# Turning normalised tokens by DMA transposes instead of TensorE transposes, in a linear-attention and channel-mix block

## The diff under test

SyncE issues eight transposing DMAs per group, from the normalised group `xn_tm` straight into `XF`, two groups ahead of TensorE's use. TensorE's transposes and VectorE's copies are gone, with their semaphores `pe_t` and `dv_xt`; who waited for them waits for the DMAs' semaphores `d_t0` to `d_t3`.

```diff
     def tensor(pe):
-        def x_transposes(gg):
-            pe.wait_ge(sem["dv_xn"], gg + 1)
-            if gg > 0:
-                pe.wait_ge(sem["dv_xt"], gg)
-            for c in range(NCH):
-                cs = slice(c * 128, (c + 1) * 128)
-                t = pe.transpose(PB[7][:, cs], xn_tm[gg % 3][:, cs], ident)
-            t.then_inc(sem["pe_t"], 1)
...
         for gg in range(GPT, NGG):
-            pe.wait_ge(sem["dv_xt"], gg + 1)
+            pe.wait_ge(sem["d_t%d" % (gg % 4)], 16 * NCH * (gg // 4 + 1))
             for h in range(2):
                 k_half(gg, h)
                 v_half(gg, h)
-                if h == 0 and gg + 1 < NGG:
-                    x_transposes(gg + 1)
             kv(gg - 1)
...
     # VectorE, apply(gg)
             if gg >= 3:
-                dve.wait_ge(sem["pe_t"], gg - 2)
+                dve.wait_ge(sem["d_t%d" % ((gg - 3) % 4)], 16 * NCH * ((gg - 3) // 4 + 1))
...
-        def x_evacuate(gg):
-            ti, col = gg // GPT, 16 + 128 * (gg % GPT)
-            dve.wait_ge(sem["pe_t"], gg + 1)
-            if gg % GPT == 0 and ti >= 2:
-                dve.wait_ge(sem["pe_v"], 2 * GPT * (ti - 1))
-                dve.wait_ge(sem["d_xn%d" % (ti % 2)], 16 * (ti // 2))
-            dve.tensor_copy(XF[ti % 2][:, :, col:col + 128],
-                            PB[7][:, :]).then_inc(sem["dv_xt"], 1)
...
     # SyncE
+        def transpose_x(gg):
+            ti, col = gg // GPT, 16 + 128 * (gg % GPT)
+            sp.wait_ge(sem["dv_xn"], gg + 1)
+            if gg % GPT == 0 and ti >= 2:
+                sp.wait_ge(sem["pe_v"], 2 * GPT * (ti - 1))
+                sp.wait_ge(sem["d_xn%d" % (ti % 2)], 16 * (ti // 2))
+            for c in range(NCH):
+                sp.dma_start(XF[ti % 2][:, c, col:col + 128],
+                             xn_tm[gg % 3][:, c * 128:(c + 1) * 128],
+                             transpose=True).then_inc(sem["d_t%d" % (gg % 4)], 16)
...
+        for gg in range(2):
+            transpose_x(gg)
         for gg in range(NGG):
             if gg + 4 < NGG:
                 load_x(gg + 4)
+            if gg + 2 < NGG:
+                transpose_x(gg + 2)
             if gg % GPT == GPT - 1:
                 ti = gg // GPT
                 s, i, q = ti // NT, ti % NT, ti % 2
-                sp.wait_ge(sem["dv_xt"], gg + 1)
+                for g in range(4):
+                    sp.wait_ge(sem["d_t%d" % g], 16 * NCH * (ti + 1))
                 sp.dma_start(xnT_h[s, :, :, i * TT:(i + 1) * TT],
                              XF[q][:, :, 16:528]).then_inc(sem["d_xn%d" % q], 16)
```

More of the change, by code:

```diff
@@ L15 @@
 SEM_NAMES = [
-    "d_id", "d_mu", "d_bcm", "d_bo", "d_wk0", "d_wk1", "d_wv0", "d_wv1", "d_wt", "d_x0", "d_x1", "d_x2", "d_x3", "d_xn0", "d_xn1",
+    "d_id", "d_mu", "d_bcm", "d_bo", "d_wk0", "d_wk1", "d_wv0", "d_wv1", "d_wt", "d_x0", "d_x1", "d_x2", "d_x3", "d_xn0", "d_xn1", "d_t0", "d_t1", "d_t2", "d_t3",
     "d_xf0", "d_xf1", "d_r0", "d_r1", "d_r2", "d_y0", "d_y1", "d_y2",
-    "pe_t", "pe_k", "pe_v", "pe_kv",
+    "pe_k", "pe_v", "pe_kv",
     "pe_kvt", "pe_p", "pe_q", "pe_den", "pe_kf", "pe_bc", "pe_r", "pe_vf", "pe_at",
-    "dv_init", "dv_mean", "dv_tmp", "dv_nv", "dv_nmr", "dv_xn", "dv_xt",
+    "dv_init", "dv_mean", "dv_tmp", "dv_nv", "dv_nmr", "dv_xn",
     "dv_kmin", "dv_kf", "dv_ext", "dv_pad", "dv_mr", "dv_mk", "dv_kvt", "dv_p",
@@ L174, in tensor @@
         pe.wait_ge(sem["d_id"], 16)
-        x_transposes(0)
         for h in range(2):
@@ L180, in tensor @@
                 if h == 0:
-                    pe.wait_ge(sem["dv_xt"], gg + 1)
+                    pe.wait_ge(sem["d_t%d" % (gg % 4)], 16 * NCH)
                 k_half(gg, h)
-                if h == 0 and gg + 1 < GPT:
-                    x_transposes(gg + 1)
         for h in range(2):
@@ L188, in tensor @@
                 v_half(gg, h)
-                if h == 0 and gg == 3:
-                    x_transposes(GPT)
                 if h == 1 and gg > 0:
@@ L208, in tensor @@
                 pe.wait_ge(sem["dv_ext"], s + 1)
-                if ti == 0:
-                    pe.wait_ge(sem["dv_xt"], NGG)
-                else:
+                if ti > 0:
                     pe.wait_ge(sem["dv_qn"], NCH * ti)
@@ L417, in vector @@
             apply(gg)
-            x_evacuate(gg)
         for h in range(2):
@@ L424, in vector @@
                     apply(3)
-                    x_evacuate(3)
                 if h == 1 and gg == 0:
@@ L431, in vector @@
                 k_feature(gg, h)
-        x_evacuate(4)
         apply(5)
@@ L442, in vector @@
             k_feature(gg, 0)
-            if gg + 1 < NGG:
-                x_evacuate(gg + 1)
             if gg + 2 < NGG:
```

## The program it belongs to

```python
def reference(x, wq, wk, wv, wo, bo, W_r, W_k, W_v, mu_r, mu_k):
    xn = layernorm(x)                                   # over the 1024 channels
    # linear attention, 16 heads of 64
    qf, kf = elu(xn @ wq.T) + 1, elu(xn @ wk.T) + 1     # per head
    v = xn @ wv.T
    kv = einsum('bhsd,bhse->bhde', kf, v)               # over all 4096 tokens
    denom = sum(qf * sum(kf, tokens), -1) + 1e-6
    attn = (qf @ kv / denom) @ wo.T + bo
    # channel mix
    xp = xn shifted by one token
    xr, xk = mu_r * xn + (1 - mu_r) * xp, mu_k * xn + (1 - mu_k) * xp
    ffn = sigmoid(xr @ W_r) * (square(relu(xk @ W_k)) @ W_v)
    return x + attn + ffn
```

## The kernel as it stood

| | us |
|---|---|
| three runs | 1753.19, 1755.24, 1756.9 |
| the profiled execution, own time | 1758.88 |
| its span (slowest core; cores from 1749.6) | 1757.3 |
| PE busy in the span | 1688.4 (96%) |
| VectorE busy | 1128.5 (64%) |
| ScalarE busy | 798.4 (45%) |
| DMA queue of SyncE, share of 16 engines' span | 23.4% |

### One profiled run, no edit

The page is one execution under the profiler, slowest core; times in us unless marked ns, Lnnn a source line. Parts: engine busy times, 40 slices in busy tenths (PEclk is TensorE's granted clock), DMA queues, the critical chain, the costliest instruction groups (busy, mean ns, idle before and its releaser), DMA issues.

```text
span 1757.3 us, 26741 instructions; the slowest of 8 cores (1749.6 to 1757.3 us)
## 1 busy us (share of the span) xinstructions
PE 1688.4 (96%) x8329; PEld 777.1 (44%) x8496; DVE 1128.5 (64%) x1766; ACT 798.4 (45%) x1426; POOL 168.0 (10%) x82
## 2 busy tenths in 40 slices
PE   2899999999997999999999999999999999999998
PEld 1455555455553444444444444444444444444444
DVE  2455555655556676676767667676676766767663
ACT  2566666566663534434344343434434344343440
POOL 0000000000001020111201112011110211102010
PEclk9999999999998999999999999999999999999999
DMA  9355464553322031221302213021221312213111
GB/s 166 87 133 144 122 157 119 129 148 97 109 85 97 1 121 36 86 73 50 120 35 88 71 50 120 33 90 49 73 85 61 97 49 73 84 59 99 49 48 61
DMA packets 76090, 151.69 MB, mean 86 GB/s; under 512 B 4128, under 2 KB 51232, under 8 KB 75952
## 3 DMA queue, kind: packets, MB, share of 16 engines
q1 hardware_dynamic: 61392, 135.29, 23.4%
q0 software_dynamic: 14560, 14.68, 6.1%
HBM read 114.30 MB, written 50.33 MB: 94 GB/s over the span
## 4 chain that ended last, share of the span: by engine, by line
PE 92%; DVE 2%; issue 2%; DMA 2%; ACT 1%; DVEq 0%; ACTq 0%; SPq 0%; POOLq 0%
PE B L229 13%; PE B L299 13%; PE B L287 13%; PE B L309 13%; PE B L253 12%; PE B L156 11%; PE B L141 11%; PE B L241 2%; PE B L261 2%; PE B L127 2%; PE B L168 2%; DMA WT_wk<-wk 2%; DVE aT L363 1%; ACT eT L561 0%; DVE B L498 0%
## 5 line engine op out<-in xcount | busy, mean ns | idle before, releaser
L679 POOL TENSOR_TENSOR xb<-xb,bo_bc 128x1024 f32<-128x1024 f32 x64 | 155.4, 2428 | 1202.4 <-DMA xb<-x 1024.3
L141 PE MATMUL B<-WT_wk,XF 128*128 128x512 bf16 x995 | 244.7, 386 | 22.5 <-DMA WT_wk<-wk 14.2
L655 ACT ACTIVATE th<-B 128x512 f32<-128x512 f32 x128 | 76.4, 597 | 409.9 <-PE B L287 251.5
L156 PE MATMUL B<-WT_wv,XF 128*128 128x512 bf16 x994 | 239.2, 379 | 3.5 <-DVE kf_tm L371 1.9
L299 PE MATMUL B<-WT_wvf,k_act 128*128 128x512 bf16 x1004 | 240.0, 379 | 1.1
L287 PE MATMUL B<-WT_wr,xr 128*128 128x512 bf16 x1004 | 239.7, 379 | 1.3 <-issue 0.3
L253 PE MATMUL B<-xk,WT_wkf 128*128 128x512 bf16 x1000 | 230.7, 379 | 1.7 <-issue 0.6
L229 PE MATMUL B<-XF,WT_wq 128*128 128x512 bf16 x1002 | 224.0, 381 | 1.3 <-issue 0.2
L517 DVE SCALAR_TENSOR_TENSOR th<-th,B 128x512 f32<-128x512 f32 x128 | 87.9, 687 | 166.3 <-PE B L299 166.1
L628 ACT ACTIVATE eT<-aT 128x512 f32<-128x512 f32 x128 | 80.2, 630 | 194.5 <-DVE aT L489 194.5
L371 DVE SCALAR_TENSOR_TENSOR kf_tm<-B,eT 128x512 bf16<-128x512 f32 x128 | 88.5, 692 | 122.1 <-ACT eT L561 122.1
(11 more groups left out here) (72 smaller groups left out, 1863.7 us busy)
## 6 DMA issues: line engine op xcount, KB each, us to landing
x_tm<-x SPq DMA_DIRECT2D x64, 512.0 KB, 4.4
xb<-x SPq DMA_DIRECT2D x64, 512.0 KB, 3.5
y<-xb SPq DMA_DIRECT2D x64, 512.0 KB, 2.7
xnt<-XF SPq DMA_DIRECT2D x16, 1024.0 KB, 8.0
XF<-xnt SPq DMA_DIRECT2D x14, 1056.0 KB, 7.4
WT_wk<-wk POOLq DMA_DIRECT2D x2, 1024.0 KB, 31.4
WT_wv<-wv POOLq DMA_DIRECT2D x2, 1024.0 KB, 47.5
WT_wq<-wq POOLq DMA_DIRECT2D x2, 1024.0 KB, 11.9
```

Source lines behind the costliest of these rows:

```text
L141: m = pe.matmul(PS[b][:, :], XF[q][:, c, ts], WT["wk"][:, c, HS[h]], start=(c == 0), stop=(c == NCH - 1))
L156: m = pe.matmul(PS[b][:, :], XF[q][:, c, ts], WT["wv"][:, c, HS[h]], start=(c == 0), stop=(c == NCH - 1))
L679: gp.tensor_tensor(xb[ga % 3], xb[ga % 3], bo_bc, ALU.add).then_inc(sem["gp_xb"], 1)
```

## On the chip

New time over old: 1.1518, so slower.

The change made the kernel slower: 2024.09 us against 1755.2 us, a ratio of 1.1518 (95% interval 1.149 to 1.1547), some 269 us. The medians count every run, while the ratios, and times given for single runs, leave out those in which the cores of one die showed a lower clock and took longer, here one of 2193.34 us. The profiled execution took 2021.63 us, its slowest core spans 2020.1 us.

The account below looks back on a forecast made before the run. The prediction took TensorE to bound the first part: 1755 us, less 29 us for the transposes leaving it, plus 8 us given back, made 1734 us. The range was 1720 to 1950 us.

Parts of the forecast that it names:

- What bounds the first part: TensorE: First part, 64 groups: TensorE sets the pace at 8.0 us per group, leaving room for the DMA and VectorE.
- What leaves TensorE: First part: eight transposes per group leave TensorE's stream, 0.45 us per group, 29 us over 64 groups.
- An issue costs 0.53 us: SyncE, first part: a transposing DMA issues like the many-piece store; eight take 4.2 us, within a group's 8 us.
- The strongest way to the other side: First part: at 1.3 us per transposing DMA SyncE sets the pace, some 190 us lost, about 1945 us; slower 0.45.
- Break-even near 0.9 us each: SyncE, first part: the cost per transposing DMA at which the change would neither gain nor lose, near 0.9 us.
- The wait for a landing: First part: 4.4 us for a 512 KB load, hidden as transposes are asked for about 11 us before TensorE needs them.
- 8 us are given back for the crowded start: First 50 us: transposes share the engines with the weights, and loads of x queue behind transposes; some 8 us lost.

## Afterwards

### Why the prediction was wrong

The main cause of the measured outcome is that one transposing DMA holds SyncE's sequencer for 1.23 us (1.25 us at eight times the size), and eight per group fill it. A group of the first part then takes 12.0 us where TensorE, which had set the pace, needs 7.8 us; 64 times the difference is some 270 us. Three runs show it. With the change SyncE waited 10.0 us in 700 us of the first part, while TensorE waited on blocks in most groups. With the eight DMAs of a group put into one of eight times the size, whose issue took 1.25 us, the kernel took 1765.3 us beside 1758.1 us: of the loss of 269 us some 7 us were left, 0.3% of the time by the ratio. With plain copies of the same bytes and rows, issued in 0.59 us each, it took 1831.3 us. The weights of the second part, which pass at the same time, are not the main cause: from 15 us after the issue of their last piece to group 56, a group with the change still took 11.1 us, before it 7.8 us.

Point by point:

- *What bounds the first part: TensorE.* Right for the kernel before.
- *What leaves TensorE: 0.45 us per group, 29 us in all.* Right as a size, and shown where SyncE does not bind: with one DMA per group the step between KV products was 7.36 us against 7.81 us.
- *An issue costs 0.53 us, as for the many-piece store.* This is the step that failed. It took the price of a plain copy for that of another kind of instruction, whose row no trace had shown; it was 1.23 us, and eight with the gaps between them took 10.0 us, not 4.2 us. The Trainium skill, "VectorE: DVE Perf Modes", section "The three transpose paths", gives 1309 ns for a 128x128 block through the DMA crossbar. The trace's issue, 1232 ns, is near that figure, while the block landed 2.4 us after its issue.
- *The strongest way to the other side: 1.3 us each, 11 us per group, about 1945 us.* The mechanism was right and ranked second by a little, 0.45 against 0.50. Its size was short by 79 us (2024 us were measured): the prediction counted 8 x 1.3 + 0.53 us against 8.0 us for TensorE, where the step before is 7.8 us, and the trace has, per group from group 8 to 56, 10.53 us of transposes (the groups whose blocks were issued right behind the store of a tile took 12.2 us of issue on average, the others 9.7 to 10.1), 0.54 us for the load, 0.13 us for the store and, for what is left of the 12.03 us, gaps and short waits of 0.8 us.
- *Break-even near 0.9 us each.* Wrong. It asked only whether SyncE's issues fit into a group. With 5.15 us per group on SyncE, by plain copies or by four transposing DMAs with TensorE turning the other four blocks, the kernel still took 1831.3 and 1829.7 us.
- *The wait for a landing fits behind the two groups by which the transposes are asked for ahead, and 8 us are given back for the crowded start.* About right for the start, too small for the rest. With one DMA per group the first KV products came 9.2 us later than before (80.9 against 71.7 us) and the last 3.6 us later (564.6 against 561.0 us). As 63 steps at 0.45 us less are 28 us, some 22 us went into single long groups in between. That is how the expected gain was lost even there.
- *What the prediction did not have: the seam, where the second part begins.* SyncE now issues the second part's first load of `XF` behind the transposes of group 62, and ScalarE waits for it with its work on the last groups still behind. Its wait before the change (us, times; tile view of `xnt`) and with it (us in total, times, longest; 200 to 800 us):

```profile
  ACT th L577: 1.6, 1
```

```profile
ACT th L545 <- DMA XF<-xnt: 21.8, 1, 21.8
```

The step between KV products there took 33.1 us, before 12.0 us, and 19.2 us with one DMA per group. No run issued that load elsewhere, so its price is read from the traces alone.

What sets the remaining 75 us with four blocks turned by DMA and four by TensorE is only partly known. The steps between its KV products, once per group, place most of it: within 11 us of each of the ten issues of a piece of the second part's weights a step of 9.4 to 14.8 us begins, where the median is 7.58 us, and the steps from the first of these pieces to 15 us after the last add up to 57 us above that median (before the change, 2 us above its 7.81). A store falls in every fourth group too, but with the weights in and the stores going on, the step was 7.9 us. The step at the seam was 25.0 us, 13 us longer than before. Issuing the loads of x ahead of the transposes took away ScalarE's wait for x (56.3 us between 100 and 450 us) and lengthened TensorE's wait for the blocks (25.1 to 45.6 us), at the same total time. Once the last weights were in, the kernel with the loads ahead ran at 7.58 us per group with no such wait. That points to late landings while loads, transposes and weights share the DMA engines, with the transposes asked for two groups ahead, but it is argued and not shown: transposes asked for earlier, or weights loaded at another time, were not tried.

The lower clock of TensorE is a consequence and not the cause: with the change its granted clock was 0.85 to 0.87 from 200 to 800 us, but from 100 us on it fell only where TensorE had stood idle, and the second part ran at 1.00. With one DMA per group, where TensorE waited little, it was 0.98 from 200 to 560 us.

### What to carry to other kernels

Price a DMA twice: by when it lands, and by how long its instruction holds the queue that issues it; multiply the second by the count per step and compare it with the step of the engine that sets the pace. A kind of instruction that no row shows has no known price, and that of a neighbour is not a likeliest case. Where the issue is by the instruction, fold the blocks into one: the same 256 KB cost 10.0 us of SyncE as eight DMAs and 1.25 us as one. (The Trainium skill, "DMA: Bandwidth & Descriptors", section "Rules for kernel authors", advises to put many small transfers into one large one, as those under 64 KB are mostly overhead; for these of 32 KB the runs agree, with 1.23 us of issue for one and 1.25 us for 256 KB.)

### What the runs showed of the hardware

- The issue of a transposing DMA took 1.23 us for 32 KB and 1.25 us for 256 KB; a plain copy of the same 32 KB took 0.59 us, a load of 512 KB 0.52 us.
- Single issues took far longer: up to 3.7 us with eight per group (at 107 us, soon after a piece of the weights was issued) and 11.6 us with one per group (at 18 us, while the first loads and weights were under way). What held them is not shown.
- TensorE ran slowly at first after a wait. In the timeline of the kernel after, a K half that began after 11.3 us of idle time ran its eight matmuls in 3.52 us, the group's other K half in 1.89 us. The granted clock was 0.53 from 413.1 to 416.6 us, so nearly all of the first ran at the lower of the two levels, 1.2 GHz, and 1.00 from 418.2 us, which is 2.4 GHz.

```profile
413.08 3.52 PE L132 MATMUL B<-WT_wk,XF 128*128 128x512 bf16 x8 [11.32 <-DMA XF<-xn_tm]
...
418.17 1.89 PE L132 MATMUL B<-WT_wk,XF 128*128 128x512 bf16 x8
```
